# Normalisations on ScalarE, small chains on GpSimd, and a new order of the steps in a Mamba and mixture-of-experts block

**Profiler page.** One profiled execution on the slowest core, in us unless ns is written; L12 is line 12 of the kernel. 1 busy time (PEld: TensorE's weight loads), 2 busy tenths in 40 slices (PEclk: granted clock), 3 DMA queues, 4 the chain that ended last, 5 costly groups with the idle time before them and its releaser, 6 DMA issues.

```text
span 2532.8 us, 48158 instructions
## 1 busy us (share of the span) xinstructions
PE 2340.5 (92%) x14936; PEld 1952.9 (77%) x14936; DVE 2120.1 (84%) x4582; ACT 1434.0 (57%) x3788; POOL 1272.9 (50%) x1428
## 2 busy tenths in 40 slices
PE   2689999999999999999999999999999999999998
PEld 2578788877787778788787787887788787878876
DVE  4478888888889888888878888988888988888876
ACT  1376655565555655665555655556655556566551
POOL 1155545545545545545545544555545554554553
PEclk6699999999999999999989999999999999999999
DMA  3000000000000000000000000000000000000000
GB/s 106 13 18 16 19 16 20 26 26 26 18 16 25 21 26 26 18 17 25 20 26 27 18 25 17 20 26 26 20 24 16 20 26 26 20 24 18 18 20 19
DMA packets 62922, 59.08 MB, mean 23 GB/s; under 512 B 10096, under 2 KB 62160, under 8 KB 62672
## 3 DMA queue, kind: packets, MB, share of 16 engines
q1 hardware_dynamic: 62672, 56.01, 7.3%
HBM read 39.22 MB, written 16.78 MB: 22 GB/s over the span
## 4 chain that ended last, share of the span: by engine, by line
issue 55%; POOL 22%; PE 11%; DVE 9%; ACT 2%; POOLq 1%; DMA 0%; SPq 0%; DVEq 0%; ACTq 0%
POOL y L394 4%; PE pe L1122 4%; POOL state L389 4%; POOL xs L375 3%; PE pa L1122 3%; POOL x L405 3%; POOL xd L381 2%; POOL x L434 2%; DVE y L898 2%; PE pd L1122 2%; DVE feat L810 1%; DVE eacc L999 1%; DVE e3in L865 1%; POOL eacc L430 1%; PE py L1122 1%
## 5 line engine op out<-in xcount | busy, mean ns | idle before, releaser
L999 DVE SCALAR_TENSOR_TENSOR eacc<-pe,wg,eacc 128x256 f32<-128x256 f32 x1024 | 491.6, 480 | 53.9 <-PE pe L1122 24.2
L1122 PE MATMUL pe<-e_hi,h_hi 128*128 128x512 f32 x1024 | 467.2, 456 | 19.1 <-DVE eacc L999 16.9
L810 DVE SCALAR_TENSOR_TENSOR feat<-pa,cw,feat 128x512 f32<-128x512 f32 x576 | 429.0, 745 | 39.5 <-ACT feat L521 30.9
L583 ACT ACTIVATE lm<-pd,e3in 128x128 f32<-128x128 f32 x1024 | 289.0, 380 | 247.6 <-PE pd L1122 247.6
L1122 PE MATMUL pe<-e_lo,h_hi 128*128 128x512 f32 x1024 | 410.1, 400 | 0.0
L1122 PE MATMUL pe<-e_hi,h_lo 128*128 128x512 f32 x1024 | 407.2, 398 | 0.0
L594 ACT ACTIVATE lm<-lm,lndt 128x128 f32<-128x128 f32 x1024 | 328.0, 407 | 0.0
L521 ACT ACTIVATE feat<-pa,cb,cw 128x512 f32<-128x512 f32 x192 | 149.2, 777 | 264.8 <-PE pa L1122 264.8
L1122 PEld LDWEIGHTS py<-xt,mm 128*128 128x128 f32 x2048 | 242.6, 193 | 40.8 <-DVE mm L880 25.9
L1122 PE MATMUL pa<-h_hi,w_hi 128*128 128x260 f32 x768 | 231.7, 302 | 44.2 <-DVE feat L810 40.1
L394 POOL TENSOR_TENSOR y<-y,xd 128x512 f32<-128x512 f32 x128 | 164.4, 1285 | 211.4 <-DVE y L888 211.2
(11 more groups left out here) (169 smaller groups left out, 6079.9 us busy)
## 6 DMA issues: line engine op xcount, KB each, us to landing
xin<-_attn_hidden_states_dram SPq DMA_DIRECT2D x32, 512.0 KB, 4.1
xres<-_attn_hidden_states_dram SPq DMA_DIRECT2D x128, 128.0 KB, 2.1
out_dram<-x SPq DMA_DIRECT2D x128, 128.0 KB, 2.1
feat<-in_L_wmod_dram SPq DMA_DIRECT2D x1, 1536.0 KB, 6.8
feat<-in_L_attn_W_in_dram SPq DMA_DIRECT2D x1, 1024.0 KB, 6.1
gz<-in_L_ffn_expert_w_dram SPq DMA_DIRECT2D x1, 1024.0 KB, 9.2
x<-in_L_ffn_expert_w_dram SPq DMA_DIRECT2D x1, 1024.0 KB, 11.5
mm<-in_L_attn_W_out_dram SPq DMA_DIRECT2D x1, 512.0 KB, 7.1
```

The lines of the kernel that those rows point to most:

```text
L583: last = act.activation(lm[:, h], pd[:, h // 4, h % 4 * P:(h % 4 + 1) * P], ACT.Relu, scale=-1.0, bias=e3in[:, x.q, 0, x.t, h:h + 1])
L810: dve.scalar_tensor_tensor(out=acc, in0=pa[:, :, 1 + j:1 + j + HT], scalar=cw[:, f, j:j + 1], in1=acc, op0=ALU.mult, op1=ALU.add).then_inc ...
L999: dve.scalar_tensor_tensor(out=eacc[:, x.j], in0=pe_[:, i % 2, e * DM:(e + 1) * DM], scalar=wg[:, x.q, x.t, c:c + 1], in1=eacc[:, x.j], op ...
L1122: return pe.matmul(o, lhsT=l, rhs=r, start=start, stop=stop, skip_group_check=True)
```

**Starting point.**

| what | before |
|---|---|
| median of 3 runs | 2540.7 us (2538.1 to 2542.51) |
| the profiled execution | 2534.47 us, span 2532.8 us |
| TensorE busy | 2340.5 us, 92% of the span |
| VectorE busy | 2120.1 us, 84% |
| ScalarE busy | 1434.0 us, 57% |
| GpSimd busy | 1272.9 us, 50% |

**Reference program.**

```python
h = _layernorm(x) * (1 + ca) + sa
zxbcdt = h @ W_in                                   # 256 -> 512 + 768 + 8
xBC = silu(_causal_dwconv(xBC, conv_w, conv_b))     # 4 taps
dt = softplus(dt + dt_bias)
dA_cs = cumsum(dt * -exp(A_log))                    # per chunk
Lmat = where(causal, exp(dA_cs_i - dA_cs_j), 0)
y = (scores * Lmat) @ xt + decayed state + x * D
y = y * silu(z); y = y * rsqrt(mean(y * y) + EPS) * norm_w
x = x + ga * (y @ W_out)
h = _layernorm(x) * (1 + cb) + sb
p = softmax(h @ gate_w + gate_b); w = p * (p >= 0.1); w = w / sum(w)
out = x + gb * sum_e w_e * (h @ expert_w[e] + expert_b[e])   # 8 experts
```

**Change tried.** Both layernorms' scaling moves from VectorE to ScalarE, with a bias of minus mean times reciprocal deviation that GpSimd makes. The step size (softplus) and decay arithmetic, the three bf16 parts of the cumulative sums, and the gate's subtraction, products and selection move from VectorE to GpSimd, some in one more operation than before. The absolute value moves to ScalarE. The accumulation over the experts is issued in eight steps of one expert, not four of two. The lists of all engines are in a new order, and the last accumulations of a tile come up to two tiles earlier.

```diff
             def n_rstd(pool, x):
...
                 pool.tensor_tensor(rstd1[:], ve1[:], neghalf[:], ALU.pow).then_inc(S["n_rstd"], 1)
+                pool.wait_ge(S["n_rstd"], 2 * x.g + 1)
+                pool.tensor_tensor(nmr1[:], nmean1[:], rstd1[:], ALU.mult).then_inc(S["n_rstd"], 1)
...
+            def w1_(pool, x):
+                pool.wait_ge(S["u"], 2 * (x.g + 1))
...
+                pool.tensor_scalar(w1[:], u[:], 1.0, None, ALU.add).then_inc(S["w1"], 1)
+                pool.wait_ge(S["w1"], 3 * x.g + 1)
+                pool.tensor_scalar(nc1[:], w1[:], -1.0, None, ALU.add).then_inc(S["w1"], 1)
+                pool.wait_ge(S["w1"], 3 * x.g + 2)
+                pool.tensor_tensor(nc1[:], nc1[:], u[:], ALU.subtract).then_inc(S["w1"], 1)
+
+            def dts_(pool, x):
+                pool.wait_ge(S["dtb"], x.n + T)
+                pool.tensor_scalar(rl[:], v[:], 0.0, None, ALU.max).then_inc(S["dts"], 1)
+                pool.wait_ge(S["ln"], x.g + 1)
+                pool.wait_ge(S["dts"], 5 * x.g + 1)
+                pool.tensor_tensor(sp1[:], rl[:], lnw[:], ALU.add).then_inc(S["dts"], 1)
...
+                pool.tensor_tensor(dA[:], dt[:], rep(a_rep[:], T, NH), ALU.mult).then_inc(S["dts"], 1)
+
+            def parts_(pool, x):
+                pool.wait_ge(S["cse"], x.g + 1)
...
+                pool.tensor_copy(parts[:, :, 0], e3in[:, x.q, 0]).then_inc(S["parts"], 1)
...
+                pool.tensor_tensor(parts[:, :, 2], r1[:], parts[:, :, 1], ALU.subtract).then_inc(S["parts"], 1)
...
+            def gsub_(pool, x):
+                pool.wait_ge(S["gmax"], x.g + 1)
+                pool.tensor_tensor(lgt[:], lgt[:], spread(gmax[:], T, NE), ALU.subtract).then_inc(S["gsub"], 1)
+
+            def wsel_(pool, x):
+                pool.wait_ge(S["grec"], 2 * (x.g + 1))
+                pool.tensor_tensor(pr[:], pexp[:], spread(grec[:], T, NE), ALU.mult).then_inc(S["wsel"], 1)
...
+                pool.tensor_scalar(wsel[:], pr[:], THRESHOLD, None, ALU.is_ge).then_inc(S["wsel"], 1)
...
+            def gate_(pool, x):
+                pool.wait_ge(S["wrec"], 3 * (x.g + 1))
...
+                pool.tensor_tensor(wg[:, x.q], wsel[:], spread(wrec[:], T, NE), ALU.mult).then_inc(S["gate"], 1)
...
+                do(w1_, pool, n - 4)
+                do(halo, pool, n)
+                do(dts_, pool, n - 4)
+                do(n_lo, pool, n)
+                do(parts_, pool, n - 4)
+                do(x2r_, pool, n - 6)
+                do(es_, pool, n - 4)
+                do(n_lo, pool, n + 2)
...
+            def n_xn(act, x):
+                act.wait_ge(S["n_rstd"], 2 * (x.g + 1))
+                act.activation(xin[:, x.t], xin[:, x.t], ACT.Identity, bias=nmr1[:, x.t:x.t + 1],
+                               scale=rstd1[:, x.t:x.t + 1]).then_inc(S["n_xn"], 1)
+
+            def xn2_(act, x):
+                act.wait_ge(S["rstd2"], 2 * (x.pair + 1))
...
+                act.activation(xn2[:, x.j], x2[:, x.n % NX2], ACT.Identity, bias=nmr2[:, x.j:x.j + 1],
+                               scale=rstd2[:, x.j:x.j + 1]).then_inc(S["xn2"], 1)
...
-            def n_xn(dve, x):
-                dve.wait_ge(S["n_rstd"], x.g + 1)
-                dve.tensor_scalar(xin[:, x.t], xin[:, x.t], mv1[:, x.t, 0:1], rstd1[:, x.t:x.t + 1],
-                                  ALU.subtract, ALU.mult).then_inc(S["n_xn"], 1)
...
-            def exD(i):
+            def exD(c):
                 def step(dve, x):
+                    i = c // 2
                     dve.wait_ge(S["expA" if i % 2 else "expD"], 2 * x.n + i // 2 + 1)
...
+                    dve.scalar_tensor_tensor(out=eacc[:, x.j], in0=pe_[:, i % 2, c % 2 * DM:(c % 2 + 1) * DM], scalar=wg[:, x.q, x.t, c:c + 1],
+                                             in1=eacc[:, x.j], op0=ALU.mult, op1=ALU.add).then_inc(S["exD"], 1)
...
+                do(tA1, dve, n - 4)
+                do(xD5, dve, n - 13)
+                do(yTlo_, dve, n - 8)
+                do(xD6, dve, n - 13)
+                do(y1_, dve, n - 7)
+                do(M_, dve, n - 7)
+                do(n_ag, dve, n + 1)
+                do(lg_, dve, n - 10)
                 do(tB1, dve, n - 4)
+                do(gmax_, dve, n - 12)
                 do(tC1, dve, n - 4)
...
             def cs_(pe, x):
-                pe.wait_ge(S["dts"], 4 * (x.g + 1))
+                pe.wait_ge(S["dts"], 5 * (x.g + 1))
```

More of the change, by code:

```diff
@@ L104, in adaln_mamba_moe @@
         rstd1 = sb("rstd1", [P, T])
+        nmean1 = sb("nmean1", [P, T])
+        nmr1 = sb("nmr1", [P, T])
         hf = sb("hf", [P, KT, HT])
@@ L147, in adaln_mamba_moe @@
         rstd2 = sb("rstd2", [P, 2])
+        nmean2 = sb("nmean2", [P, 2])
+        nmr2 = sb("nmr2", [P, 2])
         xn2 = sb("xn2", [P, 2, DM])
@@ new lines, in dts_ @@
+            def dts_(pool, x):
[4 more added lines that the diff above has]
+                pool.tensor_tensor(sp1[:], rl[:], lnw[:], ALU.add).then_inc(S["dts"], 1)
+                pool.wait_ge(S["w1"], 3 * (x.g + 1))
+                pool.wait_ge(S["dts"], 5 * x.g + 2)
+                pool.tensor_tensor(dt[:], sp1[:], nc1[:], ALU.subtract).then_inc(S["dts"], 1)
+                if x.g >= 1:
+                    pool.wait_ge(S["lndt"], x.g)
+                pool.wait_ge(S["dts"], 5 * x.g + 3)
+                pool.tensor_scalar(dtc[:], dt[:], DT_MIN, None, ALU.max).then_inc(S["dts"], 1)
+                if x.g >= 1:
+                    pool.wait_ge(S["cs"], x.g)
+                pool.tensor_tensor(dA[:], dt[:], rep(a_rep[:], T, NH), ALU.mult).then_inc(S["dts"], 1)
@@ new lines, in parts_ @@
+            def parts_(pool, x):
+                pool.wait_ge(S["cse"], x.g + 1)
+                if x.g >= 1:
+                    pool.wait_ge(S["csT"], x.g)
+                pool.tensor_copy(parts[:, :, 0], e3in[:, x.q, 0]).then_inc(S["parts"], 1)
+                pool.wait_ge(S["parts"], 4 * x.g + 1)
+                pool.tensor_tensor(r1[:], e3in[:, x.q, 0], parts[:, :, 0], ALU.subtract).then_inc(S["parts"], 1)
+                pool.wait_ge(S["parts"], 4 * x.g + 2)
+                pool.tensor_copy(parts[:, :, 1], r1[:]).then_inc(S["parts"], 1)
+                pool.wait_ge(S["parts"], 4 * x.g + 3)
+                pool.tensor_tensor(parts[:, :, 2], r1[:], parts[:, :, 1], ALU.subtract).then_inc(S["parts"], 1)
@@ L370, in xs_, with es_ @@
+            def es_(pool, x):
+                pool.wait_ge(S["cse"], x.g + 1)
+                pool.wait_ge(S["lndt"], x.g + 1)
+                pool.tensor_tensor(e3in[:, x.q, 1], e3in[:, x.q, 2], e3in[:, x.q, 0], ALU.subtract).then_inc(S["es"], 1)
+                pool.wait_ge(S["es"], 2 * x.g + 1)
+                pool.tensor_tensor(e3in[:, x.q, 1], e3in[:, x.q, 1], lndt[:, x.q], ALU.add).then_inc(S["es"], 1)
             def xs_(pool, x):
@@ L424, in h2lo_ @@
                                    ALU.subtract).then_inc(S["h2lo"], 1)
+            def gsub_(pool, x):
[4 more added lines that the diff above has]
+                pool.tensor_tensor(pr[:], pexp[:], spread(grec[:], T, NE), ALU.mult).then_inc(S["wsel"], 1)
+                pool.wait_ge(S["wsel"], 3 * x.g + 1)
+                if x.g >= 1:
+                    pool.wait_ge(S["wrec"], 3 * x.g)
+                pool.tensor_scalar(wsel[:], pr[:], THRESHOLD, None, ALU.is_ge).then_inc(S["wsel"], 1)
+                pool.wait_ge(S["wsel"], 3 * x.g + 2)
+                pool.tensor_tensor(wsel[:], wsel[:], pr[:], ALU.mult).then_inc(S["wsel"], 1)
+            def gate_(pool, x):
+                pool.wait_ge(S["wrec"], 3 * (x.g + 1))
+                if x.g >= 2:
+                    pool.wait_ge(S["exD"], 8 * T * (x.g - 1))
+                pool.tensor_tensor(wg[:, x.q], wsel[:], spread(wrec[:], T, NE), ALU.mult).then_inc(S["gate"], 1)
+                pool.wait_ge(S["gate"], 4 * x.g + 1)
+                if x.g >= 1:
+                    pool.wait_ge(S["wgT"], x.g)
+                for part in range(2):
+                    pool.tensor_copy(wg3[:, :, part], wg[:, x.q]).then_inc(S["gate"], 1)
+                pool.wait_ge(S["gate"], 4 * x.g + 3)
+                pool.tensor_tensor(wg3[:, :, 2], wg[:, x.q], wg3[:, :, 1].bitcast(F32), ALU.subtract).then_inc(S["gate"], 1)
             def og_(pool, x):
@@ L433, in out_ @@
                 pool.wait_ge(S["og"], x.n + 1)
+                pool.wait_ge(S["xn2"], x.n + 1)
                 pool.tensor_tensor(x2[:, x.n % NX2], eacc[:, x.j], x2[:, x.n % NX2], ALU.add).then_inc(S["out"], 1)
-            for n in range(-4, NTILE + 16, T):
+            for n in range(0, NTILE + 16, T):
                 do(x2r_, pool, n - 9)
-                do(out_, pool, n - 15)
+                do(y2_, pool, n - 8)
                 do(ve2_, pool, n - 10)
                 do(rstd2_, pool, n - 10)
+                do(xs_, pool, n - 7)
+                do(og_, pool, n - 14)
                 do(xd_, pool, n - 7)
-                do(xs_, pool, n - 7)
+                do(y2_, pool, n - 7)
```

(202 more changed lines are left out.)

342 lines of the change are left out of this document (99 added, 243 removed).

**Effect.** New time over old: 0.9435, so faster.

The changed kernel takes 2395.68 us (median of 4 runs, 2393.17 to 2398.16) where the kernel before took 2539.4 us beside it: a ratio of 0.9435, 95% interval 0.9416 to 0.9454, or 144 us less. The profiled execution has a span of 2396.4 us, 136.4 less than the profiled one of before; sums over the span are out of those 136.4.

The account below looks back on a forecast made before the run. TensorE was taken to set the pace, able to gain only its idle 4.6%, about 115 us, plus a little in start and tail. A bit under half back gave 2540.7 - 50, about 2490 us, range 2420 to 2565.

Parts of the forecast that it names:

- the ceiling: TensorE's recorded idle time mid-run, 4.6% or about 115 us over the run, taken as all it could gain besides start and tail.
- the share of it: Of TensorE's 115 us of idle time, a bit under half was expected back, 50 us.
- the order at nothing: The new order of the engines' lists had no term in the forecast time.
- The sum: The whole kernel's forecast time: 2540.7 - 50, about 2490 us.
- an emptier VectorE: Four row groups, 146.8 us, leave VectorE; its share falls from 87% to 80% or lower, returning part of TensorE's idle time.
- The price: Longer step-size and bf16-part chains through GpSimd before TensorE's cumulative sums; if costing 2 us more per group than gained, near 2,605 us.
- The loads: Mid-run busy shares: VectorE 87% to 80% or lower, GpSimd 52% to about 64%; ScalarE gains some 3.5 us per group; neither fills.

**Why the prediction was wrong.**

The direction was right and the size was not: 50 us of gain were forecast, with 2,420 us as the lower end, and 144 were measured.

**The cause of the gain.** TensorE no longer stands for VectorE. Before, it was idle for 4.6% of the stretch from 1,000 to 1,600 us, and every wait that the trace names for it from 400 to 2,400 us, 84.4 us in all, ended on VectorE. In the changed kernel it is idle there for 0.5%, and a group of four tiles takes 70.6 us in place of 75.7. Two things together brought this: VectorE is busy for 12.0 us less per group, 5.3 of them because its own operations run shorter in the new order, and the new lists put no long wait ahead of the steps that TensorE needs.

Neither half gave the gain by itself as it was tried. With the moved work in the old order (and the accumulation in pairs) the kernel took 2511.2 us, 0.8% less than before; with the new order and all work back on VectorE 2557.77, 1.0% more; with both 2395.68, 5.7% less. That the place of a wait counts is shown: with the normalisations' waits for GpSimd added to VectorE's list, and no operation, the kernel took 2508.02 us, and with the normalisations themselves back on VectorE it took 2530.61 at the places of these waits and 2401.74 with three of the eight a few places later. That the room on VectorE is needed as well is likely, but not shown cleanly. With 28 spare operations per group on VectorE, and no wait on another engine added, the gain was gone (2532.2 us), but half of TensorE's idle time in that run came behind one lump of three of them. The two runs with one half alone also have a wait of their own in VectorE's list, up to 3.9 us per group for ScalarE in the first and up to 2.6 us for GpSimd in the second, so what each half is worth at its best is open.

The chain that ended last does not tell a fast kernel from a slow one here. By engine, in the kernel before, in the changed one, and in the run of 2530.61 us:

```profile
issue 55%; POOL 22%; PE 11%; DVE 9%; ACT 2%; POOLq 1%; DMA 0%; SPq 0%; DVEq 0%; ACTq 0%
PE 88%; issue 3%; POOL 1%; ACT 1%; DVE 0%; POOLq 0%; ACTq 0%; DVEq 0%
PE 86%; issue 7%; DVE 2%; POOL 2%; ACT 2%; DMA 0%; SPq 0%; POOLq 0%; DVEq 0%; ACTq 0%
```

**The step that failed: the ceiling, the share of it, and the order at nothing.** The prediction took TensorE's recorded idle time in the middle (1,000 to 1,600 us), 4.6% or 115 us over the run, as all there was, and expected a bit under half of it, 50 us. In fact idle time in the middle fell to 0.5%, so nearly all of it came back, and recorded idle time over the whole span fell by 87.5 us. Another 48.9 us came out of TensorE's busy time, with the same 14,936 matmuls. Their records overlap (0.40 us long, 0.23 from start to start), so the first part of each stall counts as busy. For instance, of the three matmuls that make one product of the experts, the first fell from 456 to 436 ns in the mean, 20.6 us in all, and the two behind it by 2 ns each. The sum also had no term for the new order of the lists. The mechanism that it did name, an emptier VectorE, gave 22 us with the lists in the old order (2511.2 us where the kernel before took 2533.2 beside it), less than the 50 forecast.

The granted clock has a part in it. From 200 to 2,200 us of the profiled executions it stood at its lower level (1.2 GHz) for 71.5 us before and for 10.2 after. TensorE started 4.0 matmuls per us there against 6.2 at the upper level (2.4 GHz) before, and 4.6 against 6.6 after, so by an estimate from these rates, 71.5 x (1 - 4.0 / 6.2) - 10.2 x (1 - 4.6 / 6.6), about 22 us of the difference are the clock's. The mean over the span does not show this: it was 0.966 and 0.984 in the profiled executions, but 0.964 to 0.978 in the other executions of the kernel before and 0.973 to 0.984 in the four of the changed one.

**The price that did not come.** Longer chains through GpSimd were to hold TensorE before the cumulative sums and their transposes. In the changed kernel TensorE waited for GpSimd once after 400 us, for 2.3 us. The chain of the step size did get longer: from the last biased step size of a group to its decays it took 4.1 us before and takes 5.6 (medians of 32 groups), but it still ends 1.3 us before the cumulative sums start, 2.3 before the change. The chain of the bf16 parts got shorter, from 4.1 us to 1.3 between the copy that starts it and the last part, and its four operations went from 944 + 612 + 181 + 205 = 1942 ns on VectorE to 211 + 245 + 209 + 245 = 910 on GpSimd, in the mean of the whole span. The new order alone did most of that: with this work back on VectorE the chain took 1.3 us too.

**The loads came out right, in part by luck.** GpSimd was forecast at about 64% in the middle and is at 387.69 of 600 us, 65%. But 9 us per group were to be added and 6.1 were (39.5 to 45.6 us); the share came out because the group became shorter, and at the old 75.7 us it would be 60%. VectorE was forecast at 80% or lower and is at 75%. ScalarE was underrated: eight normalisations take 4.7 us per group, not 3.5, and its table loads rose from 64 to 190, which is 162 us. The order did that, for with the moved work in the old order they stayed at 64. ScalarE still did not fill up (78%).

**What the parts are worth**, in points of the ratio to the kernel before (one point is 1% of its time; the whole gain is 5.65). The normalisations were listed first in the sum and mattered least. Back on VectorE, with three of the eight a few places later, they cost 0.5 points of the ratio (2401.74 us). At the earlier places they cost 5.5 points (2530.61 us), because VectorE then stood 3 us per group for a deviation from GpSimd. The waits alone, without any operation, cost 4.6 points (2508.02 us), and operations of the same size without the waits 0.7 (2409.24 us). The small chains back on VectorE cost 3.2 points (2469.75 us), with a wait of 38.9 us for ScalarE's logarithm that came with them. So of the work that moved, the chains mattered most, by load or by that wait, and the busy share alone does not tell the time: VectorE was at 80% in a run of 2401.74 us and at 71% in one of 2508.02.

**What stays open.** Where a moved step stands in a list was chosen by hand in each run that put work back or kept the old order, so the best time of either half by itself is not known. The new order with all work back on VectorE and no wait ahead of the steps that TensorE needs was not run, nor were the 28 spare operations spread out. The single accumulation steps were not tried alone.

**What to carry to other kernels.**

Where every engine takes its list in order, price a moved step by what stands behind it in the list it leaves and in the list it enters, not by its duration: here a wait of some 3 us per group cost 4.6% of the time, and 3.4 us of work per group without a wait 0.7%. Before moving an operation because it is long, see whether it is long at its place: 5.3 of the 12.0 us per group that VectorE lost came with the order, on VectorE itself. Do not take the recorded idle time of pipelined matmuls as the ceiling of a gain; compare the distances of their starts.

**What the runs showed of the hardware.**

Small operations between SBUF tiles ran long on VectorE while GpSimd worked. VectorE and GpSimd in the kernel before, in order of time (start us, duration us):

```profile
1062.82 2.02 POOL L389 TENSOR_TENSOR state<-state,e 128x512 f32<-128x512 f32 x1
1063.86 1.01 DVE L854 CAST parts<-e3in 128x32 bf16<-128x32 f32 x1
...
1064.80 0.72 POOL L434 TENSOR_TENSOR x<-eacc,x 128x256 f32<-128x256 f32 x1
1064.91 0.66 DVE L856 TENSOR_TENSOR r<-e3in,parts 128x32 f32<-128x32 f32 x1
1065.61 0.18 DVE L858 CAST parts<-r 128x32 bf16<-128x32 f32 x1
```

The cast of 32 columns takes 1.01 us and ends at 1064.87, 0.03 us after GpSimd's operation at 1064.84; the subtraction ends at 1065.57, 0.05 after GpSimd's at 1065.52. With GpSimd idle a cast of the same size takes 0.18. So their length on VectorE was waiting. The gate's subtraction went from 1278 ns to 237 on GpSimd, but also to 525 when it stood on VectorE in the new order with all the moved work, and the threshold of the gate from 945 to 192 there: a good part of the gain is the place and not the engine.

The Trainium skill, GPSIMD Engine Reference, Specifications, says that GpSimd shares its SBUF interfaces with VectorE and that they collide where VectorE has two SBUF inputs or runs in a two-port mode. The trace agrees for the subtraction, which has two SBUF inputs; the cast has one, and no run here shows in which mode it ran. It also fits that the accumulation, which reads PSUM, hardly changed (480 and 477 ns), while the gating product of two SBUF tiles fell from 898 to 687, and to 688 with all the moved work back on VectorE in the new order. A cast that stayed on VectorE went the other way, from 429 to 787 ns. The Trainium skill, Perfetto Trace Analysis, Optimizing Scalar/DVE Operations, says that moving work between these two engines might not help. No run here separates the move from the order; on VectorE in the new order the gate's product and threshold took 192 ns each, where GpSimd takes 238 for the product and 297 + 252 for the threshold in two steps.
